# A four-layer graph and expert network: maxima inside the router loops, residual additions on GpSimd alone, a mean from partial sums, and matrix pieces issued ahead of weights

## What was changed

In `route`, VectorE takes the maxima of tile c-1 and the places of tile c-2 between the copy of tile c+1 and the logits of tile c; the last tiles follow the loop. All 25 residual additions go to GpSimd. In `pooled_ffn`, a tile's copy becomes one instruction for each half, each of which also sums its columns; the mean is reduced from these 2 x 25 sums, and GpSimd's addition of beta to x waits for `scaled` (the experts' weights have been scaled) where it waited for the last normalized tile. In graph layers the weights and bias rows are issued after 4 matrix pieces (`dense_layer`, except the first layer, which has `aside`) or after 2 pieces (`half_layer`).

```diff
@@ dense_layer
-        for held, at in loads:
-            sp.dma_start(held, at).then_inc(s["in"], 16)
         if aside:
+            for held, at in loads:
+                sp.dma_start(held, at).then_inc(s["in"], 16)
             aside[0][1].sync(sp)
         for i, (b, q) in enumerate(parts):
+            if i == DEEP and not aside:
+                for held, at in loads:
+                    sp.dma_start(held, at).then_inc(s["in"], 16)
@@ half_layer
-        for held, at in loads:
-            sp.dma_start(held, at).then_inc(s["in"], 16)
         for i, (b, g) in enumerate(parts):
+            if i == 2:
+                for held, at in loads:
+                    sp.dma_start(held, at).then_inc(s["in"], 16)
@@ residual additions
-def add_even(nc, k, pool, prepared, residual):
-    for c in range(0, TILES, 2):
+def add_rows(nc, k, pool, prepared, residual):
+    for c in range(TILES):
         pool.wait_ge(prepared, c + 1)
         nc.gpsimd.tensor_tensor(k.x[:, c, :], k.x[:, c, :], residual(c), ALU.add)
-def add_odd(nc, k, dve, c, prepared, residual):
-    dve.wait_ge(prepared, c + 1)
-    nc.vector.tensor_tensor(k.x[:, c, :], k.x[:, c, :], residual(c), ALU.add)
@@ route
-                    if c % 2 and add is not None:
-                        add_odd(nc, k, dve, c, s["prepared"], add)
+                def peak(c):
+                    dve.wait_ge(s["biased"], c + 1)
+                    nc.vector.max(best[:, c, :], logits[:, c, :]).then_inc(s["peaked"], 1)
+                def find(c):
+                    dve.wait_ge(s["peaked"], c + 1)
+                    nc.vector.max_index(which[:, c, :], best[:, c, :], logits[:, c, :]).then_inc(s["found"], 1)
                 ahead(0)
                 for c in range(TILES):
                     if c + 1 < TILES:
                         ahead(c + 1)
+                    if c >= 1:
+                        peak(c - 1)
+                    if c >= 2:
+                        find(c - 2)
                     dve.wait_ge(s["scored"], c + 1)
...
-                for c in range(TILES):
-                    ins = nc.vector.max(best[:, c, :], logits[:, c, :])
-                link(ins)
-                for c in range(TILES):
-                    ins = nc.vector.max_index(which[:, c, :], best[:, c, :], logits[:, c, :])
-                link(ins)
+                peak(TILES - 1)
+                for c in range(TILES - 2, TILES):
+                    find(c)
+                dve.wait_ge(s["found"], TILES)
@@ pooled_ffn
+        part_sums = sb("part_sums", [P, KD, TILES])
-                pool.wait_ge(s["prepared"], TILES)
+                pool.wait_ge(s["scaled"], 1)
                 pool.wait_ge(s["whole"], 32)
                 nc.gpsimd.tensor_tensor(k.x[:], k.x[:], wide(edge[:, 1, :]), ALU.add).then_inc(s["shifted"], 1)
...
-                    nc.vector.tensor_scalar(yt[:, :, c * P:(c + 1) * P],
-                                            turn_psum[:, c % 2, 0:D].rearrange("p (b n) -> p b n", b=KD), 1.0, None, ALU.mult)\
-                        .then_inc(s["turned_sb"], 1)
+                    n = height(c)
+                    for b in range(KD):
+                        got = turn_psum[:, c % 2, b * P:b * P + n]
+                        ins = nc.vector.scalar_tensor_tensor(yt[:, b, c * P:c * P + n], got, 1.0, k.ones[:, 0:n], ALU.mult, ALU.mult,
+                                                             accum_out=part_sums[:, b, c:c + 1])
+                    if n < P:
+                        ...               # copies the rest of the last tile
+                    ins.then_inc(s["turned_sb"], 1)
                 dve.wait_ge(s["turned_sb"], TILES)
-                link(nc.vector.tensor_reduce(mean[:], yt[:, :, 0:N], AX_X, ALU.add))
+                link(nc.vector.tensor_reduce(mean[:], part_sums[:], AX_X, ALU.add))
```

More of the change, by code:

```diff
@@ L1452, in route @@
     s = {n: sem(f"{m.name}_{n}") for n in ("in", "stats", "link", "prepared", "turned", "turned_sb",
-                                           "scored", "biased", "rt_turned", "rt", "exp_asked", "exp_done",
+                                           "scored", "biased", "peaked", "found", "rt_turned", "rt", "exp_asked", "exp_done",
                                            "keyed", "split", "hot", "tiled", "laned", "named", "kept_rows")}
@@ L1524, in _ @@
                     pool.wait_ge(s["in"], 16 * n_in)
-                    add_even(nc, k, pool, s["prepared"], add)
+                    add_rows(nc, k, pool, s["prepared"], add)
             @block.tensor
@@ L1585, in _ @@
                             .then_inc(s["biased"], 1)
-                dve.wait_ge(s["biased"], TILES)
-                for c in range(TILES):
-                    ins = nc.vector.max(best[:, c, :], logits[:, c, :])
-                link(ins)
-                for c in range(TILES):
-                    ins = nc.vector.max_index(which[:, c, :], best[:, c, :], logits[:, c, :])
-                link(ins)
+                peak(TILES - 1)
+                for c in range(TILES - 2, TILES):
+                    find(c)
+                dve.wait_ge(s["found"], TILES)
                 link(nc.vector.tensor_copy(k.key[:, :].rearrange("p (t c) -> p t c", c=K), which[:, :, 0:K]))
@@ L2178, in _ @@
                     dve.wait_ge(s["turned"], c + 1)
-                    nc.vector.tensor_scalar(yt[:, :, c * P:(c + 1) * P],
-                                            turn_psum[:, c % 2, 0:D].rearrange("p (b n) -> p b n", b=KD), 1.0, None, ALU.mult)\
-                        .then_inc(s["turned_sb"], 1)
+                    n = height(c)
[4 more added lines that the diff above has]
+                    if n < P:
+                        ins = nc.vector.tensor_scalar(
+                            yt[:, :, c * P + n:(c + 1) * P],
+                            turn_psum[:, c % 2, 0:D].rearrange("p (b n) -> p b n", b=KD)[:, :, n:P], 1.0, None, ALU.mult)
+                    ins.then_inc(s["turned_sb"], 1)
                 dve.wait_ge(s["turned_sb"], TILES)
-                link(nc.vector.tensor_reduce(mean[:], yt[:, :, 0:N], AX_X, ALU.add))
+                link(nc.vector.tensor_reduce(mean[:], part_sums[:], AX_X, ALU.add))
                 nc.vector.tensor_scalar(mean[:], mean[:], 1.0 / N, None, ALU.mult).then_inc(s["mean"], 1)
```

## The program it belongs to

```python
# first, second and fourth expert layer (2 of 8, 1 of 32, 2 of 16 experts for each row)
logits = tokens @ router_w.T              # the second and fourth add a bias
rw, re = top_k(softmax(logits), TOP_K)    # argmax in the second
...
# third expert layer: one choice of 2 of 8 experts for all rows, from the mean row
logits = jnp.mean(x, axis=1) @ Wr + br
...                                       # softmax, capacity scale, softmax, top 2
# graph layers: a 3125 x 3125 matrix, built from 50000 edges, times a dense operand
msgs = dense[edge_src] * edge_val[:, None]
out = segment_sum(msgs, edge_dst, num_segments=N)
```

## Where the time went without the edit

| what | value |
|---|---|
| median of 3 runs | 3514.07 us (3508.93 to 3514.41) |
| the profiled execution: its own time, span | 3507.7 us, 3505.6 us |
| TensorE, VectorE, ScalarE, GpSimd busy | 77%, 41%, 27%, 49% of the span |
| L1572, VectorE's copy of a transposed tile, x75 | 31.7 us, 424 ns each, 25.5 us idle before it, 25.2 of them until TensorE's transposes L1540 |
| L1584 and L1581, VectorE's logits, x50 and x25 | 9.1 and 4.0 us; 11.6 and 3.7 us idle before them, until TensorE's products L1554 |
| L1589 MAX8, L1592 FIND_INDEX8, x75 each | mean 162 and 171 ns |
| L1445, VectorE's residual additions, x24 | 413 to 890 ns, median 416 |
| L1439, GpSimd's, x26 | 722 to 886 ns, median 727 |
| stretch 1238 to 1274.5 us (first router) | TensorE busy 30.1 us, VectorE 24.0, granted clock 0.50 |
| L2179, VectorE's copies in the third expert layer, x25 | 424 ns each, 6.4 us idle before them |

### Its profile

One profiled execution on the slowest core, in us unless ns is written; L12 is line 12 of the kernel. 1 busy time (PEld: TensorE's weight loads), 2 busy tenths in 40 slices (PEclk: granted clock), 3 DMA queues, 4 the chain that ended last, 5 costly groups with the idle time before them and its releaser, 6 DMA issues. The chain is left out here.

```text
span 3505.6 us, 44946 instructions
## 1 busy us (share of the span) xinstructions
PE 2716.8 (77%) x14264; PEld 1648.5 (47%) x14265; DVE 1452.7 (41%) x4756; ACT 936.1 (27%) x2265; POOL 1726.7 (49%) x1269
## 2 busy tenths in 40 slices
PE   2344468988799957579989959699879799967991
PEld 1122223444344546544545545344479455557981
DVE  8899952443355462452330153431233300061226
ACT  3899920000243322330110011030134300012323
POOL 2888878881486016788188216488010300014545
PEclk9999999999899959889999955599889899968995
DMA  7999877765899626654154134454000444318994
GB/s 268 299 287 295 284 241 202 206 189 188 298 369 327 220 73 218 201 116 91 33 121 91 31 114 140 130 122 89 18 27 0 129 128 126 94 40 295 344 338 133
DMA packets 444104, 605.99 MB, mean 173 GB/s; under 512 B 167007, under 2 KB 346337, under 8 KB 433940
## 3 DMA queue, kind: packets, MB, share of 16 engines
q1 hardware_dynamic: 287828, 532.66, 43.6%
q0 software_dynamic: 130896, 50.61, 12.0%
q10 hardware_dynamic: 25200, 20.49, 1.7%
HBM read 423.29 MB, written 180.32 MB: 172 GB/s over the span
## 5 line engine op out<-in xcount | busy, mean ns | idle before, releaser
L565 POOL DMA_INDIRECT table_t<-sums,index_from x392 | 637.1, 1625 | 227.8 <-issue 118.6
L565 POOL DMA_INDIRECT table_pairs<-sums,index_to x392 | 608.2, 1552 | 190.7 <-issue 119.3
L882 PE MATMUL sum_psum<-abuf,y 128*128 128x512 f32 (+1 forms) x1400 | 566.3, 564 | 71.2 <-DMA abuf<-table_pairs 50.1
L1190 PE MATMUL sum_psum<-abuf,pieces 128*128 128x512 f16 (+1 forms) x3150 | 614.9, 353 | 5.3 <-DVE pieces L1235 5.3
L882 PEld LDWEIGHTS sum_psum<-abuf,y 128*128 128x128 f32 x1400 | 253.4, 193 | 373.1 <-issue 298.0
L1190 PEld LDWEIGHTS sum_psum<-abuf,pieces 128*128 128x128 bf16 x3150 | 277.7, 98 | 312.1 <-DVE pieces L1235 6.2
L1730 POOL DMA_INDIRECT m_x_xin<-tokens,gather_i x178 | 173.9, 977 | 278.4 <-POOLq L1492 225.1
L882 PE MATMUL sum_psum<-abuf,acc 128*128 128x512 f32 (+1 forms) x700 | 293.5, 583 | 4.8 <-DMA abuf<-table_pairs 4.8
L1736 POOL DMA_INDIRECT results<-m_x_yo,land_i x178 | 175.2, 984 | 206.3 <-DVE m_x_yo L1851 136.4
L1800 PE MATMUL m_x_hp<-m_x_xt,m_x_wa 128*128 128x128 f32 (+1 forms) x1720 | 256.4, 301 | 23.3 <-DMA m_x_wa<-in_L_ffn_w_dram 7.2
L1786 PE MATMUL m_x_yp<-m_x_wb,m_x_h 128*128 128x256 f32 (+2 forms) x860 | 252.8, 427 | 14.9 <-ACT m_x_h L1829 10.9
(11 more groups left out here) (425 smaller groups left out, 3544.6 us busy)
## 6 DMA issues: line engine op xcount, KB each, us to landing
abuf<-table_pairs SPq DMA_DIRECT2D x300, 512.0 KB, 7.5
table_pairs<-zero SPq DMA_DIRECT2D x50, 1600.0 KB
abuf<-table_counts SPq DMA_DIRECT2D x90, 640.0 KB, 4.4
table_t<-zero SPq DMA_DIRECT2D x25, 1600.0 KB, 5.6
abuf<-table_t SPq DMA_DIRECT2D x150, 256.0 KB, 2.6
m_x_wa<-in_L_ffn_w_dram SPq DMA_DIRECT2D x65, 512.0 KB, 5.0
m_x_wb<-in_L_ffn_w_dram SPq DMA_DIRECT2D x65, 512.0 KB, 6.6
table_counts<-peeled ACTq DMA_DIRECT2D x150, 128.0 KB, 8.1
```

Of the source, the lines that this page charges most:

```text
L565: nc.gpsimd.indirect_dma_start(table[:, :], bass.IndirectOffsetOnAxis(ap=index[:, g, j:j + 1], axis=0), k.sums[:, g, j, 0:width], None, co ...
L882: mm = nc.tensor.matmul(k.sum_psum[:, b % 2, f, 0:n], h[:, c, f * P:(f + 1) * P], operand(i % ring, c - q * QUART, n), start=(c == 0), sto ...
L1190: mm = nc.tensor.matmul(k.sum_psum[:, b % 2, f, 0:n], pieces[:, v, c, f * P:(f + 1) * P], k.abuf[:, i % RING_HALF, c - g * AHEAD, 0:n], st ...
```

## Forecast, written ahead of the run

Stages are serial, each place costed by what ends last there; TensorE paces the router loops. 14 + 6.5 + 3 - 5 = 18.5 us off 3514 gives 3496 us, 8 times in 10 between 3486 and 3508.

## Measured

Faster: a run takes 0.73% less time than it did.

The changed kernel takes 3487.53 us (median of 4 runs, 3487.43 to 3489.19) against 3513.82 us (4 runs of before, 3508.93 to 3514.41). The medians differ by 26.3 us. The ratio is 0.9927, 95% interval 0.9915 to 0.9939: faster by 0.73%. The profiled execution has a span of 3485.6 us; that of before had 3505.6, and its own time of 3507.7 us was under its kernel's median.

A forecast was written before the change was run, and what follows sets the result against it.

The forecast's parts named there:

- the serial tail of the three routers: Routers: maxima and searches fit VectorE's idle time; of a 5.35 us tail some 0.6 remain; about 14 us saved.
- The forecast's way to the other side: GpSimd's additions hold searches, 0.3 us on 75 tiles, 22 us; late bias row 9 us; about 3522 us; slower 0.05.
- The mean: Third expert layer: reduction 6.66 to about 0.2 us, product 2.45 to about 0.2, copies cost 2; net 6.5 us saved.
- 2 had been put: Third expert layer: two half copies with sums take longer than one copy of 0.42 us; 2 us on 25 tiles.
- The reading that GpSimd's addition had held the product: Third expert layer: the 2.45 us product ends with GpSimd's 13.67 us addition, so was held; moved, about 0.2 us.
- slack in the first expert tiles: Third expert layer: the moved addition overlaps the first tiles of expert work, which has slack; no cost put.
- The last graph layer: TensorE waits for its first piece though normalized rows come earlier; issuing it before four loads saves about 3 us.
- the second graph layer's 5 us: Bias row lands later behind four 512 KB pieces; VectorE's chain and TensorE's first product wait; costs about 5 us.
- The half layers: Half layers start behind VectorE's pieces and gain nothing from the new load order.

The follow-up runs named there:

- five variants: The changed kernel with one part put back in each, all but the one with weights and bias rows first in the last graph layer; 3484.67 to 3501.87 us.
- the six experiments: Six kernels, each the changed one with one part put back; 3484.67 to 3501.87 us, ratios to before 0.9929 to 0.9976.

## Review

### Why it came out 26 us faster where 18 were forecast

**The main cause is the serial tail of the three routers.** The forecast said that TensorE paces the loop, that VectorE's idle time takes a maximum and a search for each tile, and that of a tail of 5.35 us some 0.6 remain, 14 us in three routers. That was right, and a little small: from the first copy to the cast the three routers became 4.9, 6.1 and 5.3 us shorter, 16.2 in all, at an unchanged period of 1.161 us for a tile. In a stretch of 26 us inside the first loop TensorE was busy for 26.00 us before and 25.75 after, each time at a granted clock of 0.50 (which is 1.2 GHz, the lower level). The second router, with 32 experts, had the longer tail, and the first router's alone had been taken for all. With maxima and searches put behind the loops again, all else as changed, 15.4 us came back in those stretches and the time was 3501.9 us against 3487.5 (0.9976 of before, against 0.9927).

**The residual additions on GpSimd have no part in it.** With the odd ones on VectorE again the period stayed 1.161 us and the time was 3484.7 us (0.9930 of before, against 0.9927). The forecast's way to the other side, searches held by GpSimd's additions and a period longer by 0.3 us, did not come about: in the first router a search took 159 ns, against 160 before, while GpSimd added for 17.15 us at a stretch. Only two of the three routers have such additions at all.

**The mean: 7.5 us where 6.5 were forecast.** The reduction went from 6.66 to 0.20 us, the product of two columns from 2.45 to 0.17, and the copies with sums cost 1.2 us more over 25 tiles (16.83 against 15.62 from the first copy's start to the last one's end), where 2 had been put. The reading that GpSimd's addition had held the product was right: with that addition back in its old place the product took 7.71 us and ended with it, and the stretch was 24.86 us, what it was before the change (24.87). With the addition moved and the old reduction, it was 22.58. So the sums are worth 5.3 us, but only because the addition was moved; alone they only lengthen a wait. "SBUF — State Buffer" in the Trainium skill, section "SBUF: two separate sides", describes a port pair that GpSimd shares with those VectorE instructions that run in a 2-port mode or read two inputs in SBUF (against a GpSimd instruction that reads SBUF) as "an exclusive lock, not a bandwidth split": whichever starts first has it for its whole instruction. The trace agrees as far as it goes: the product of 2 columns ended 7.71 us after its start, with GpSimd's addition, and the reduction of one input next to it took its 0.20 us. In which mode the product ran no run shows.

**The moved addition costs nothing.** The forecast counted on slack in the first expert tiles. One addition of VectorE took 6.25 us there instead of 0.42, and from the first expert product to the next layer both kernels take 193.52 us.

**The last graph layer: 5.2 us where 3 were forecast, and the 3 was right.** The forecast said that TensorE waits for its first piece though the rows are ready, and that the piece ahead of the loads saves about 3 us. The first product came 3.2 us sooner. With weights and bias rows first in this layer alone it came 7.84 us after the layer's first issue instead of 4.88, and against the two traces with the same clock at the layer's end the router was 2.9 and 3.1 us later. Another 1.6 us of the pair's 5.2 is the clock's: right behind the last product with the matrix it fell to 0.50 before and stayed at 1.00 in the changed kernel's trace, so that the last eight products with the weights took 3.57 and 1.93 us. Of the six traces with the piece ahead (the changed kernel's and those of five variants) two have that fall too, so these 1.6 us are not shown to belong to the change; in this pair they were luck.

**The step that failed is the second graph layer's 5 us.** The forecast said that the late bias row delays VectorE's chain, that TensorE's first product hangs on it, and that this costs about 5 us. The delay is there: 5.4 us at VectorE's chain and at TensorE's first product. What failed is that it is carried to the end; the router came 2.3 us later. Before, TensorE stood still for 4.8 us at the 17th piece, the first that goes into a slot used before: the ring has 16 slots, one is refilled only once VectorE and ScalarE have used its piece too, and both work on pieces only when the rare rows are done. That came 2.5 us later, counted from the layer's first issue, not 5.4: the third and fourth gather of the rare rows took 4.4 and 4.6 us from issue to use where they had taken 7.1 and 5.8, as they now ran behind the flood of pieces (DMA share 0.48 from 905 to 910 us, 1.02 before). The later start of TensorE shortened its stand to 1.6 us. That the gathers are faster for want of traffic is read from these shares and not tested by itself.

From there on TensorE's products and ScalarE's casts run nearly level, and in all eight traces the granted clock goes with which of them ends the layer. Before, it fell to 0.50 some 12 us before TensorE's last product with the matrix, which ended 346.6 us after the first issue and 1.9 us after ScalarE's last cast. In the changed kernel's trace it stayed at 1.00 up to that product, which ended at 344.4 us, sooner than before in spite of the later start, and ScalarE's last cast came at 348.3 us; TensorE waited 4.87 us for what followed it. In four other traces with the pieces ahead the clock fell as before, TensorE ended the layer, and the router came 1.7 to 3.7 us later than before. With weight and bias row first in this layer alone TensorE started 5.4 us earlier than in the changed kernel and the router 1.6 us. So the late row costs between 1.0 and 3.7 us, and a part of that spread is the clock's; what makes it fall sooner or later was not tested.

The half layers were to gain nothing, and the two stretches that hold them changed by +0.3 and -0.5 us.

The terms as measured in this pair of traces: 16.2 + 7.5 + 5.2 - 2.3 = 26.6 us, and the small differences between these stretches (-0.7, +0.3, -0.5 and +0.8) cancel; the medians differ by 26.3. The agreement is weaker than it looks, as it leaves out the last stage: the spans of the two traces differ by 20.0 us. All four terms came out on the same side of the forecast, so that the time lies near the fast end of its range, 3486 us.

**Open: the last stage.** After the last router the profiled execution of the changed kernel took 383.5 us, that of before 376.7; in the six experiments it was 379.0 to 385.1. There is one trace of before, from an execution of 3507.7 us where its kernel's median was 3513.8. If the 6.8 us belonged to the change the medians should differ by about 20 us and not 26. But two other sets of runs of before have medians of 3509.8 and 3513.2 us, 22 and 26 us above the changed kernel's. Whether some of the 6.8 us is the change's can't be settled by this.

### What to carry to other kernels

Small instructions of an engine that stands idle inside a paced loop should not wait for the loop's end: a tail of 25 maxima and 25 searches cost 5 to 6 us in each router and nothing inside the loop. When a tiny VectorE product shows microseconds in a profile, look whether its end coincides with that of a long GpSimd instruction, and move that one first, as the work saved ahead of the product otherwise turns into a longer wait. A late start of the busiest engine is a full loss only where that engine does not stand still later in the stage: in one graph layer, where TensorE ran without a pause, 3 us at the start were 3 us at the end; in another, where it stood still for a slot of the ring, 5.4 us gave 1 to 4. And before a stage's difference between two traces is put down to a change, compare the granted clock in both: here it moved 1.6 us in one stage.

### What the runs showed of the hardware

- A VectorE product of 128 x 2 float elements beside a GpSimd addition of 13.7 us took 2.45 and 7.71 us, ending with it each time, and 0.17 us alone. An addition of 128 x 256 elements with both inputs in SBUF took 6.25 us instead of 0.42, and ended with GpSimd's; the one before it, with one input in PSUM, took 0.42 us beside the same addition. A reduction (0.20 and 6.66 us) and the searches of the first router (159 and 160 ns) took the same beside GpSimd's additions and without them.
- A copy from PSUM of 128 x 128 elements that also sums them is two instructions, 0.29 and 0.08 us; the copies of two tiles took 0.92 us before and 1.00 in this form, and the period for two tiles went from 1.27 to about 1.35 us.
- The last eight products of a graph layer with its weights (moving 256 columns) took 3.57 us with the clock at 0.50 for most of them and 1.93 us at 1.00; the 700 products of the second graph layer with the matrix took 293.5 us in one trace and 285.1 in another, with more and less of it at 0.50.
- A bias row for 128 partitions landed and released its reader 4.8 us after its issue when it was second in the queue, and 8.4 us after it behind four 512 KB pieces.
